# Moving a fused expert kernel's tiles by 64 bytes in on-chip memory

## The chip, the cores and the metric

One core of one Trainium2 chip runs the whole program. The metric is the device time in microseconds, the median of several runs; lower is better. PE is the matrix engine (its weight loads are listed as PEld), DVE the vector engine, ACT the scalar engine, POOL and SP issue most of the transfers. Each engine runs its own instruction stream and meets the others at semaphores.

## The reference

For 32 samples of 128 rows and 512 features, in float32, two residual layers follow each other. `w` (32 x 8) holds eight numbers per sample: the first layer mixes eight low-rank adapters by them, the second takes the one expert with the largest number.

```python
# layer 0
out = einsum('btc,oc->bto', x, W_base) + b_base
h = einsum('btc,erc->bter', x, As)                      # 8 adapters of rank 16
x = x + out + 2.0 * einsum('bter,eor,be->bto', h, Bs, w)
# layer 1, one expert per sample
e = argmax(w, axis=-1)
up = einsum('bsd,bhd->bsh', x, W_up[e]) + b_up[e]       # 512 -> 1024
gate = einsum('bsd,bhd->bsh', x, W_gate[e]) + b_gate[e]
x = x + einsum('bsh,bdh->bsd', silu(up) * gate, W_down[e]) + b_down[e]
```

## The kernel before

**Split operands.** Every float32 operand of a matmul is held as two float32r tiles, a high part (ACT copies and rounds it) and a low part (DVE subtracts). `product` (L951 to L953) then issues three matmuls into one accumulator: high x high, high x low, low x high. Each has a stationary tile of 128 x 128 and a moving tile of 128 x 512. In the trace the weight load of a matmul is the PEld row with the same line.

**Stage one.** Eight groups of four samples. The stationary tiles are slices of `l0_hi` and `l0_lo` (first layer's weights), the moving ones `x_hi` and `x_lo`, each read as four runs of 128 columns; then the low-rank part, `low_hi` and `low_lo`, is added. The result goes to a scratch in main memory, and in a second layout (`turned`) to `nat_scratch`, from where it returns as the residual.

**Stage two.** The samples are sorted by expert, and one sample after another runs: four quarters of `up` and `gate`, then, two samples later, `down`. Here the stationary tiles belong to the sample: `x_split_even` and `x_split_odd` (its input) and `hid_split` (its hidden row; `hid_tail` for the last two samples). The moving tiles are the expert's weights `w_hi` and `w_lo`, 24 blocks of 512 columns each. When the expert changes, chunks of the next one's weights come from main memory into `raw` and `raw_late`, ACT writes `w_hi` from them and DVE `w_lo` (L737, `w_lo<-raw,w_hi`). The hidden rows are turned by way of a scratch in main memory (`hid_scratch`); ACT writes the high part of `hid_split` (L509) and DVE the low part (L845).

**Addresses.** No allocator places the tiles. `place` puts each behind the last one, at a byte offset `at[0]` that is the same in all 128 partitions and is rounded up to a multiple of `ALIGN`, 128 bytes; other names lie over tiles that are no longer in use, at offsets counted from them (`over`, or `offset=`).

```python
def place(name, cols, dt=F32, offset=None, parts=P):
    if offset is None:
        offset = at[0]
        at[0] += (4 * cols + ALIGN - 1) // ALIGN * ALIGN
    return nc.alloc_sbuf_tensor_at(name, [parts, cols], dt, offset=offset)
```

The order is `w_hi`, `w_lo` (49,152 bytes each), `raw` (24,576), `bias` (20,480), four small tiles (128, 128, 384, 128), `x1_0` and `hidden` (2,048 each), `l0_hi`, `l0_lo` (12,288 each), `xg0`, `xg1` (8,192 each), `x_hi`, `x_lo` (8,192 each), `low`, `low_hi`, `low_lo` (2,048 each). `x_split_even` lies at the start of `xg0`, `x_split_odd` at that of `x_hi`, `hid_split` 8,192 bytes behind it, `hid_tail` at the start of `raw`. Only `l0_raw` and `warm` lie over `w_lo`.

Of the kernel before, what the change touches and what calls it, by code (L numbers as in the profile page):

```python
# [52 lines left out]
ALIGN = 128  # L53
# [15 lines left out]
def program(nc, x_t, cond_row, cond_t, l0_w, l0_b, l1_w, l1_b, out):  # L69
# [5 lines left out]
    with ExitStack() as ctx:  # L75
        at = [(nc.sbuf_base + ALIGN - 1) // ALIGN * ALIGN]
# [7 lines that stand above are left out]
# [13 lines left out]
        w_hi = place("w_hi", BLOCKS * N, F32R)  # L97
        w_lo_at = at[0]
        w_lo = place("w_lo", BLOCKS * N, F32R)
        raw_at = at[0]  # L100
        raw = place("raw", RING * CH)
        bias_at = at[0]
# [996 lines left out]
```

How the kernel before makes its waits and increments, by code:

```python
        @block.sync  # L223
# [16 lines left out]
            def load_x(g, n, stores):  # L240
                sp.wait_ge(x1_stored[n], 16 * stores)
                sp.wait_ge(turn_done, (g - XB + 1) * GS)
                sp.dma_start(xg[n][:, :], x_t[g]).then_inc(x_loaded[n], 16)
# [1 line left out]
            def store_turned(g):  # L246
                sp.wait_ge(turn_done, (g + 1) * GS)
                for i in range(NQ):
                    sp.dma_start(nat_dram[bass.ds(g * GS, GS), :, :, i].rearrange("s j b n -> b (s j) n"),
                                 turned[i * QUAD:(i + 1) * QUAD, :].rearrange("b (s j n) -> b (s j) n", s=GS, j=NQ))\
                      .then_inc(nat_stored, 16)
# [1 line left out]
            def wait_converted(c):  # L254
                ready, size, index = group_of(c, early_ready, mid_ready, down_ready)
                sp.wait_ge(ready, index + 1)
            for g in range(G - 1):
                store_turned(g)
                if g + XB < G:
                    load_x(g + XB, g % XB, g // XB + 1)
                if g == 0:
                    sp.wait_ge(table_ready, 1)
                    first = entry(sp, T_FIRST, 0, E - 1)
                for c in range(2 * g, min(2 * g + 2, CHUNKS)):
                    if c >= FIRST_RING:
# [13 lines left out]
            def store(s, n):  # L282
                sample = entry(sp, T_SAMPLE, s, B - 1)
                sp.wait_ge(result_ready, s + 1)
                sp.dma_start(out[bass.ds(sample, 1)].rearrange("a t d -> t (a d)"), result[n][:, :]).then_inc(stored[n], 16)
```

## Time and profile before

| | us |
|---|---|
| runs of the kernel, median of 3 | 665.62 (665.53 to 667.26) |
| the profiled execution, its own time | 666.53 |
| its span, first to last instruction | 664.8 |
| PE busy in the span | 658.4 |
| DVE, ACT, POOL busy in the span | 366.3, 299.7, 54.1 |

The span is what the trace covers; the execution's own time is 1.7 us longer. Matmuls are pipelined: the duration printed for one overlaps the next one's, so the distance between two starts says what one costs, not its duration.

### The profile page before, as it was taken

How to read it: one execution, taken by the hardware profiler on the slowest of the kernel's cores; microseconds unless marked ns; L12 is line 12 of the kernel's file. 1: busy time of each engine (PE TensorE's matmuls, PEld its weight loads, DVE VectorE, ACT ScalarE, POOL GpSimd, SP SyncE). 2: the span in 40 equal slices, each digit the busy share in tenths (PEclk: the TensorE clock that was granted, in tenths of full speed). 3: DMA queues.
4: the chain of work that ended last, by engine and by line, in shares of the span. 5: the costliest groups of instructions: out<-in, count | busy, mean ns of one | idle time of the engine just before them, and what ended most of it. 6: DMA issues, size and time to landing. Idle time of an engine off the chain costs nothing.

```text
span 664.8 us, 11219 instructions
## 1 busy us (share of the span) xinstructions
PE 658.4 (99%) x2888; PEld 541.5 (81%) x2888; DVE 366.3 (55%) x504; ACT 299.7 (45%) x433; POOL 54.1 (8%) x109
## 2 busy tenths in 40 slices
PE   9999999999999999999999999999999999999997
PEld 6888888888888888888888888888888887888885
DVE  4878887652357264736334736334648594635633
ACT  5232333322456364635335535336556674536532
POOL 0000000003002000300000300000313130100000
PEclk9999999999999999999999999999999999999999
DMA  8487988748978865885335884337879898843222
GB/s 285 130 252 252 313 265 253 210 132 267 314 235 270 286 189 174 280 269 176 110 110 188 291 275 146 110 110 223 286 260 384 279 370 295 267 152 118 96 95 95
DMA packets 78419, 146.49 MB, mean 220 GB/s; under 512 B 7105, under 2 KB 43074, under 8 KB 76482
## 3 DMA queue, kind: packets, MB, share of 16 engines
q1 hardware_dynamic: 59040, 82.79, 39.4%
q0 software_dynamic: 13888, 54.53, 24.2%
q10 hardware_dynamic: 5474, 9.00, 3.9%
q14 instruction: 14, 0.11, 0.1%
q8 instruction: 3, 0.05, 0.0%
HBM read 104.35 MB, written 41.94 MB: 220 GB/s over the span
## 4 chain that ended last, share of the span: by engine, by line
PE 91%; DMA 5%; DVE 1%; SPq 1%; issue 1%; ACT 0%; DVEq 0%
PE bank L951 31%; PE bank L952 30%; PE bank L953 30%; DMA row<-nat_scratch 2%; DMA hid_scratch<-late 1%; DMA l_raw<-l_w 1%; DMA last_hid_t<-hid_scratch 1%; DMA hid_scratch<-late_odd 0%; SPq L300 0%; DVE hidden L831 0%; DVE hid_tail L853 0%; DVE hid_split L845 0%; ACT hid_tail L516 0%; SPq L220 0%; DVE late L838 0%
## 5 line engine op out<-in xcount | busy, mean ns | idle before, releaser
L493 ACT ACTIVATE bank<-bias 128x512 f32 (+1 forms) x128 | 76.6, 600 | 100.2 <-DVE hidden L831 75.3
L951 PE MATMUL bank<-w_hi,x_split_even 128*128 128x512 f32 x256 | 99.7, 389 | 0.0
L953 PE MATMUL bank<-w_hi,x_split_even 128*128 128x512 f32 x256 | 99.6, 389 | 0.0
L952 PE MATMUL bank<-w_lo,x_split_even 128*128 128x512 f32 x256 | 99.6, 389 | 0.0
L951 PE MATMUL bank<-w_hi,x_split_odd 128*128 128x512 f32 x256 | 99.6, 389 | 0.0
L952 PE MATMUL bank<-w_lo,x_split_odd 128*128 128x512 f32 x256 | 99.6, 389 | 0.0
L953 PE MATMUL bank<-w_hi,x_split_odd 128*128 128x512 f32 x256 | 99.6, 389 | 0.0
L951 PE MATMUL bank<-w_hi,hid_split 128*128 128x512 f32 x240 | 93.5, 390 | 0.6 <-DVE hid_split L845 0.6
L953 PE MATMUL bank<-w_hi,hid_split 128*128 128x512 f32 x240 | 93.4, 389 | 0.0
L952 PE MATMUL bank<-w_lo,hid_split 128*128 128x512 f32 x240 | 93.4, 389 | 0.0
L509 ACT ACTIVATE hid_split<-late 128x1024 fp32r<-128x1024 f32 x30 | 31.8, 1061 | 130.8 <-PE bank L953 76.6
L831 DVE TENSOR_TENSOR hidden<-bank,early 128x512 f32<-128x512 f32 x64 | 44.0, 688 | 78.3 <-PE bank L953 78.3
L819 DVE TENSOR_TENSOR bank<-row,bias 128x512 f32<-128x512 f32 x32 | 22.4, 699 | 99.7 <-DMA row<-nat_scratch 88.1
L737 DVE TENSOR_TENSOR w_lo<-raw,w_hi 128x1024 fp32r<-128x1024 f32 x54 | 63.1, 1208 | 17.4 <-ACT w_hi L542 17.3
L951 PE MATMUL bank<-x_hi,l_hi 128*128 128x512 f32 x159 | 62.0, 390 | 0.1
L953 PE MATMUL bank<-x_hi,l_lo 128*128 128x512 f32 x159 | 61.9, 389 | 0.0
L952 PE MATMUL bank<-x_lo,l_hi 128*128 128x512 f32 x159 | 61.9, 389 | 0.0
L845 DVE TENSOR_TENSOR hid_split<-late,hid_split 128x1024 fp32r<-128x1024 f32 x30 | 36.6, 1221 | 37.2 <-ACT hid_split L509 37.2
L951 PEld LDWEIGHTS bank<-w_hi,x_split_even 128*128 128x128 f32 x256 | 48.1, 188 | 10.3 <-issue 0.3
L953 PEld LDWEIGHTS bank<-w_hi,x_split_odd 128*128 128x128 f32 x256 | 48.1, 188 | 10.0
L953 PEld LDWEIGHTS bank<-w_hi,x_split_even 128*128 128x128 f32 x256 | 48.1, 188 | 10.0
L951 PEld LDWEIGHTS bank<-w_hi,x_split_odd 128*128 128x128 f32 x256 | 48.1, 188 | 10.0
(118 smaller groups left out, 880.2 us busy)
## 6 DMA issues: line engine op xcount, KB each, us to landing
raw<-l_w POOLq DMA_DIRECT2D x42, 512.0 KB, 5.9
raw_late<-l_w POOLq DMA_DIRECT2D x42, 512.0 KB, 8.8
late<-hid_scratch SPq DMA_DIRECT2D x124, 128.0 KB, 3.0
nat_scratch<-turned SPq DMA_DIRECT2D x32, 256.0 KB, 4.9
bias<-l_b POOLq DMA_DIRECT2D x8, 1024.0 KB, 7.6
hid_scratch<-late SPq DMA_DIRECT2D x16, 512.0 KB, 4.0
row<-nat_scratch SPq DMA_DIRECT2D x32, 256.0 KB, 3.3
hid_scratch<-late_odd SPq DMA_DIRECT2D x16, 512.0 KB, 4.6
```

Source lines behind the costliest of these rows:

```text
L493: nc.scalar.activation(q_ps[q][:, :], bias[:, bass.ds((run % 2) * BIAS + q * N, N)], ACT.Copy).then_inc(q_seeded, 1)
L509: nc.scalar.activation(hid_hi[:, :].rearrange("p (k i a) -> p i k a", k=KH, i=NQ), hid_t[:, :].rearrange("p (i k a) -> p i k a", k=KH, i=N ...
L737: return nc.vector.tensor_tensor(lo, whole, hi.bitcast(F32), ALU.subtract)
L819: nc.vector.tensor_tensor(d_ps[n][:, :].rearrange("t (k i a) -> t k i a", k=KD, i=NQ), resid[:, :].rearrange("t (i k a) -> t k i a", k=KD, ...
L831: nc.vector.tensor_tensor(hidden[:, :], q_ps[2 * half + 1][:, :], act_up[:, :], ALU.mult).then_inc(h_ready, 1)
L845: nc.vector.tensor_tensor(hid_lo[:, :].rearrange(by_quad, k=KH, i=NQ), hid_t[:, :].rearrange("p (i k a) -> p i k a", k=KH, i=NQ), hid_hi[: ...
L951: nc.tensor.matmul(dst, still_hi, moving_hi, start=first and not onto, stop=False, skip_group_check=onto)
L952: nc.tensor.matmul(dst, still_hi, moving_lo, start=False, stop=False, skip_group_check=onto)
L953: return nc.tensor.matmul(dst, still_lo, moving_hi, start=False, stop=last, skip_group_check=onto)
```

## The change

One line is added behind the two tiles of split weights. It raises the running offset by half of `ALIGN`, 64 bytes, so every tile placed later, and every tile laid over one of those, begins 64 bytes further on. `w_hi`, `w_lo` and what lies over `w_lo` stay where they are. No instruction, transfer or wait is added, removed or reordered.

```diff
         w_hi = place("w_hi", BLOCKS * N, F32R)
         w_lo_at = at[0]
         w_lo = place("w_lo", BLOCKS * N, F32R)
+        at[0] += ALIGN // 2
         raw_at = at[0]
         raw = place("raw", RING * CH)
         bias_at = at[0]
```

## Rows read from the trace of the kernel before

**Rows 1.** The page's head: busy time and share of each engine; granted clock in 40 slices.
```profile
PE 658.4 (99%) x2888; PEld 541.5 (81%) x2888; DVE 366.3 (55%) x504; ACT 299.7 (45%) x433; POOL 54.1 (8%) x109
...
PEclk9999999999999999999999999999999999999999
```

**Rows 2.** The page's chain that ended last: share of the span by engine.
```profile
PE 91%; DMA 5%; DVE 1%; SPq 1%; issue 1%; ACT 0%; DVEq 0%
```

**Rows 3.** Groups by line and form, PE: out<-in, count | busy us, mean ns | idle before.
```profile
L951 PE MATMUL bank<-w_hi,x_split_even 128*128 128x512 f32 x256 | 99.7, 389 | 0.0
...
L951 PE MATMUL bank<-w_hi,hid_split 128*128 128x512 f32 x240 | 93.5, 390 | 0.6 <-DVE hid_split L845 0.6
...
L951 PE MATMUL bank<-x_hi,l_hi 128*128 128x512 f32 x159 | 62.0, 390 | 0.1
...
L951 PE MATMUL bank<-low_hi,l_hi 128*128 128x512 f32 x32 | 12.5, 389 | 0.0
...
L951 PE MATMUL bank<-w_hi,hid_tail 128*128 128x512 f32 x16 | 6.4, 401 | 0.9 <-DVE hid_tail L853 0.9
```

**Rows 4.** The same groups for the weight loads (PEld): busy us, mean ns | idle before.
```profile
L952 PEld LDWEIGHTS bank<-w_lo,x_split_even 128*128 128x128 f32 x256 | 48.1, 188 | 9.9
...
L952 PEld LDWEIGHTS bank<-w_lo,hid_split 128*128 128x128 f32 x240 | 45.1, 188 | 9.3
...
L952 PEld LDWEIGHTS bank<-x_lo,l_hi 128*128 128x128 f32 x159 | 29.9, 188 | 6.2
```

**Rows 5.** Timeline of PE at the start: start us, duration us, what.
```profile
5.49 0.63 PE L969 MATMUL bank<-x_hi,l_lo 128*128 128x512 f32 x1
5.92 0.63 PE L971 MATMUL bank<-x_lo,l_hi 128*128 128x512 f32 x1
```

**Rows 6.** Two stretches: length, busy (count) by engine, granted clock, DMA share, GB/s.
```profile
4.90:6.60 1.70, 1.65 (x4) 0.78 (x3) 1.27 (x2) 1.07 (x2) 0.00 (x0) 1.00 1.06 331
...
530.00:562.00 32.00, 31.39 (x139) 25.44 (x137) 21.43 (x24) 18.53 (x25) 6.88 (x13) 1.00 0.95 342
```

**Rows 7.** Timeline of PE in the last sample's product; left out are matmuls 3 to 10 and 12 to 23.
```profile
655.83 0.47 PE L951 MATMUL bank<-w_hi,hid_tail 128*128 128x512 f32 x1 [0.86 <-DVE hid_tail L853]
656.14 0.39 PE L952 MATMUL bank<-w_lo,hid_tail 128*128 128x512 f32 x1
...
658.22 0.39 PE L952 MATMUL bank<-w_lo,hid_tail 128*128 128x512 f32 x1
...
661.17 0.39 PE L953 MATMUL bank<-w_hi,hid_tail 128*128 128x512 f32 x1
```

**Rows 8.** Waits: engine, line, for whom: us in total, times, longest us.
```profile
DVE hidden L831 <- PE bank L953: 78.3, 37, 4.0
ACT hid_split L509 <- PE bank L953: 76.6, 22, 4.1
...
PE bank L951 <- DVE hid_tail L853: 0.9, 1, 0.9
PE bank L951 <- DVE hid_split L845: 0.6, 1, 0.6
```

**Rows 9.** Timeline of the weight loads at the start of the last product.
```profile
655.80 0.19 PEld L951 LDWEIGHTS bank<-w_hi,hid_tail 128*128 128x128 f32 x1 [1.25 <-issue]
655.91 0.19 PEld L952 LDWEIGHTS bank<-w_lo,hid_tail 128*128 128x128 f32 x1
```

**Rows 10.** Costliest groups on the page: the subtraction that makes w_lo from raw.
```profile
L737 DVE TENSOR_TENSOR w_lo<-raw,w_hi 128x1024 fp32r<-128x1024 f32 x54 | 63.1, 1208 | 17.4 <-ACT w_hi L542 17.3
```

**Rows 11.** The chain that ended last in order of time: start us, us, what.
```profile
532.83 9.94 DMA hid_scratch<-late
...
546.55 12.99 DMA row<-nat_scratch
...
645.38 3.10 DMA hid_scratch<-late_odd
...
649.81 3.58 DMA last_hid_t<-hid_scratch
```

## The prediction

> **What bounds the kernel.** I read the page's head first. PE is busy 99% of the span, every slice of the PE line and of the clock line is at its highest mark, and the chain that ended last lies on PE for 91% [rows 1, 2]. So time is the number of matmuls times the distance between two starts, plus a few stalls.
>
> The groups by line and form give the count. Stage two is w against x_split_even and x_split_odd (3 lines of 256 each, so 1536), w against hid_split (3 of 240, 720) and w against hid_tail (3 of 16, 48): 2304 matmuls. Stage one is x against l0 (3 of 159 and the 3 single ones of L967 to L971, 480) and low against l0 (3 of 32, 96): 576 [rows 3]. The 389 ns printed for a matmul is pipelined and no distance. The distance comes from the weight loads, of which there is one per matmul and whose busy and idle time together fill the stretch: (48.1 + 9.9) / 256 = 226.6 ns for w_lo with x_split_even, (45.1 + 9.3) / 240 = 226.7 ns with hid_split, (29.9 + 6.2) / 159 = 227.0 ns in stage one [rows 4]. I take 226.7 ns. Stage two is then 2304 x 226.7 = 522.3 us of the 664.8, stage one 130.6 us.
>
> Two more readings matter. First, what a matmul would need alone. At the start, before 6.68 us, the float32r matmuls of L969 and L971 begin 5.92 - 5.49 = 0.43 us apart [rows 5], the later ones 0.227. I read 0.43 as the lower clock level (1.2 GHz) by its pitch, though the window's clock column prints 1.00 there too [rows 6]; half of it, 213.5 ns, is what the moving stream alone takes at 2.4 GHz. The steady pitch is therefore 13.2 ns longer than the stream. I call that the excess; whether the two operands' reads make it is what this change asks. Second, after a stall the pitch is not at its steady value at once: in the last product the second matmul begins at 656.14 and the eleventh at 658.22, 2.08 / 9 = 231.1 ns each, and from there to 661.17 thirteen pitches of 226.9 ns [rows 7]. So PE can run 4.4 ns slower per matmul with the same operands.
>
> PE stalls in few places: 0.6 us on hid_split and 0.9 us on hid_tail are all that the waits name behind the warm-up [rows 8].
>
> **The change, part by part.** It executes nothing and removes nothing: no instruction, wait or DMA is added or moved. It adds 64 bytes to the addresses of everything placed behind w_lo. Every size placed there is a multiple of 128 bytes, so all of it stays at 64 modulo 128, and it moves together.
>
> Stage one: l0_hi, l0_lo, x_hi, x_lo, low_hi and low_lo all move, so stationary and moving tiles keep their difference. Cost 0, unless the absolute address matters; that would show in these 576 matmuls first.
>
> Stage two: w_hi and w_lo (moving) stay; x_split, hid_split and hid_tail (stationary) move. From the tile sizes, counted from w_hi, l0_hi lay at byte 148,224, x_split_even at 172,800, x_split_odd and x_hi at 189,184, hid_tail at 98,304. Modulo 512 the differences of stationary and moving tile were 0 in stage one, 256 for x_split and hid_split, 0 for hid_tail. The pitch is the same in all of them to 0.4 ns (and 226.9 ns in hid_tail behind its restart) [rows 4, 7]. So a difference of 256 bytes buys or costs nothing. No row has a difference that is not a multiple of 128, so 64 is not shown, and I bound it from both sides.
>
> Lower bound: the whole excess is collision and goes: 2304 x 13.2 = 30.4 us, to 635.2. Upper bound, by the nearest row where PE runs slower on such operands: the restart's 231.1 ns held for good, 2304 x 4.4 = 10.1 us, to 675.7. A row much farther off is the restart itself, 656.14 - 655.83 = 0.31 us between two starts where nothing is overlapped; held for good it would be 2304 x 83 = 191 us. I leave it out of the range, since a load that ran behind the stream instead of beside it is not a matter of 64 bytes.
>
> I take 0, for a reason in the rows. At a restart the first load begins at 655.80 and the second at 655.91 [rows 9], so a load is through with reading its 512 bytes (128 columns of 4 bytes) in 0.11 us: 4.7 bytes per ns. The moving stream reads 2048 bytes in 213 ns: 9.6 per ns, twice that. The steady load starts with its matmul, and while it runs the moving address gains some 500 bytes on it, about four times 128. The two pass through every difference modulo 128 whatever the first one was. If bytes equal modulo 128 collide, 64 bytes change when, not how often. Against this stands that the excess is the same to 0.4 ns everywhere, which is how a fixed meeting of two streams in step would look as well.
>
> The Trainium skill, "TensorE: Matmul & The Clock Gate", section "Step-by-step: what each phase is for", says that the moving operand and the weight load have independent read ports and that loading the next weights takes no read bandwidth from the running matmul. By that the sum is 0 and neither bound can come; by the excess of 13.2 ns read as theft the change could be worth the 30.4 us above. No row before the change decides between the two.
>
> ACT and DVE: their operands move too, partly (w_lo<-raw,w_hi gets inputs 64 bytes apart). I cost that at 0: DVE is busy 55% and ACT 45%, and both wait for PE, DVE 78.3 us before hidden and ACT 76.6 us before hid_split [rows 1, 8]. What it would cost without that cover: the 54 subtractions of 1208 ns that read raw wait 17.4 us themselves, 0.32 us each [rows 10]; one that grew by more would make w_lo late by the rest, and PE with it.
>
> DMA: most transfers now end or begin in tiles 64 bytes further on. Almost all of this is hidden behind PE. The one place where it is not: at 532.83 a store of hid_turned took 9.94 us to land, then at 546.55 a load of resid 12.99 us, while the DMA engines were 95% busy; hid_split was late, and the 0.6 us above is the stall it left [rows 6, 8, 11]. Each 1% on these 22.9 us is 0.23 us of stall. Lower bound 0, as no tile comes to lie on a rounder address than before; upper bound, a run of 512 bytes (the residual's rows are such, 128 floats) costs as if it were 64 bytes longer, 12.5%, 2.9 us. I take about 1%, near the lower end, since the weight chunks that fill that stretch move in runs of 4 KB (1024 floats): 0.3 us with the end of the kernel, where 3.10 and 3.58 us of hidden-state transfers also lie on the path [rows 11].
>
> Sum: 666.53 us for the profiled execution (1.7 us more than its span, 0.9 above the median of 665.62), plus 0 plus 0 plus 0.3. Against the median: 665.9 us.
>
> **Rivals.**
>
> A, faster: the excess is a meeting of the two reads that 64 bytes avoid. For it: 13.2 ns that no wait explains, the same to the fraction of a ns. Against it: the different speeds of the two reads. Whole excess 635.2 us; half of it 650.4. Decides as soon as the stage-two pitch falls by 0.9 ns (2 us / 2304).
>
> B, slower, the other side: the tiles were in the good position, and 64 bytes put the stationary read in the way of the moving one. For it: a pitch of 231 ns exists [rows 7]. Against it: no address in the kernel is known to cause it. 665.6 + 10.1 = 675.7 us. Decides from a pitch of 227.6 ns on.
>
> C, slower by DMA: transfers into tiles at odd multiples of 64 take longer, and the congested stretch hands it to PE. For it: the 95% in that stretch [rows 6]. At the upper bound of 12.5% the 22.9 us become 2.9 us longer, 668.5 us; decides from about 9%. The Trainium skill, "DMA: Bandwidth & Descriptors", section "How a descriptor splits into AXI transactions", says that a descriptor that does not start at a multiple of 256 bytes fetches from the boundary below and pays for the unused beats; as an estimate from that section, 512 bytes starting at 64 take 18 beats in place of 16. No row shows which multiple of 128 the tiles start at.
>
> D, the change does not do what it says: a size that is not a multiple of 128 behind w_lo would undo it. None is placed there, so I give it nothing.
>
> **How the numbers follow.** No effect on the pitch 0.54, A 0.19, B 0.18, C 0.09. About 0.3% (2 us) is what a measurement of this kernel can tell from no change; the first case falls inside it. So faster 0.19, same 0.54, slower 0.27. The range runs from half of A (650) to B with C on top (675.7 + 2.9, 679); beyond the low end I leave about half of A, 0.10, beyond the high end a B worse than the restart, 0.06. The likeliest case alone spans 664.5 to 667.5.
>
> **What would show it.** Busy and idle of the weight loads of L952 divided by their number: 226.7 ns in x_split and hid_split means no effect; 213 to 220 is A, 228 to 232 is B. Stage one is the control: 227.0 must stay; if it moves too, the absolute address counts and not the difference. C shows as a longer landing of row<-nat_scratch and a longer stall near 561 us with the pitch unchanged. The prediction is wrong if the pitch in stage two moves by 0.9 ns either way.

## The result: slower by 2.2%, and the profile after

| | before | after |
|---|---|---|
| median, us | 665.89 (4 runs, 665.53 to 667.26) | 680.48 (4 runs, 680.45 to 681.15) |
| span of the profiled execution, us | 664.8 | 678.8 |

The ratio is 1.022, with a 95% interval of 1.0208 to 1.0232. The forecast was 665.9 with a range of 650 to 679; the time lies 1.5 us above the range.

The new line shifts the numbers of all later ones by one: L951 to L953 are now L952 to L954. The page's head and its chain, answering to [rows 1, 2], show PE busy for 99% of the span at an unchanged granted clock, and the chain on PE for 98% in place of 91%:

```profile
PE 673.2 (99%) x2888; PEld 540.2 (80%) x2888; DVE 366.7 (54%) x504; ACT 299.6 (44%) x433; POOL 54.3 (8%) x109
...
PEclk9999999999999999999999999999999999999999
...
PE 98%; DMA 1%; DVE 0%; ACT 0%; SPq 0%; issue 0%; POOL 0%; POOLq 0%
```

The groups of weight loads, answering to [rows 4], show where the time went (busy us, mean ns of one | idle us before):

```profile
L953 PEld LDWEIGHTS bank<-w_lo,x_split_even 128*128 128x128 f32 x256 | 47.9, 187 | 11.8
...
L953 PEld LDWEIGHTS bank<-w_lo,hid_split 128*128 128x128 f32 x240 | 44.9, 187 | 11.1
...
L953 PEld LDWEIGHTS bank<-x_lo,l_hi 128*128 128x128 f32 x159 | 30.0, 189 | 6.2
```

The load itself takes 187 ns after 188; what grew is the idle time between two loads, from 9.9 to 11.8 us in 256 loads. Busy plus idle by the count is (47.9 + 11.8) / 256 = 233.2 ns in stage two with x_split and (44.9 + 11.1) / 240 = 233.3 with hid_split, against 226.6 and 226.7. Stage one, where both operands moved together, stays where it was ((30.0 + 6.2) / 159 = 227.7, the start of the kernel included; its timeline gives 226.8). 2304 matmuls by 6.65 ns are 15.3 us. The last product, answering to [rows 7], shows the same; from the second start (670.03) to the eleventh (672.12) are 232 ns each, and from there to the last 3.03 / 13 = 233 ns, so here it does not settle at 227 any more:

```profile
669.71 0.48 PE L952 MATMUL bank<-w_hi,hid_tail 128*128 128x512 f32 x1 [0.86 <-DVE hid_tail L854]
670.03 0.39 PE L953 MATMUL bank<-w_lo,hid_tail 128*128 128x512 f32 x1
...
672.12 0.39 PE L953 MATMUL bank<-w_lo,hid_tail 128*128 128x512 f32 x1
...
675.15 0.40 PE L954 MATMUL bank<-w_hi,hid_tail 128*128 128x512 f32 x1
```

The waits of PE, answering to [rows 8], have lost one line. The 0.6 us on hid_split near 561 us are gone, presumably because slower matmuls leave the transfers more time. 15.3 - 0.6 = 14.7; the spans differ by 14.0. The other 0.7 us are starts of the kernel before that lie too far apart: 0.3 us in the slow restart around that stall, and 0.2 us each at two hitches near 550 and 649 us, where two distances in a row are 0.28 to 0.33 us. The timeline after has none of the three.

```profile
PE bank L1007 <- POOL warm L350: 1.5, 1, 1.5
PE bank L952 <- DVE hid_tail L854: 0.9, 1, 0.9
```

### The profile page after: what moved, and what is told of

Its sections match the earlier page's. It is cut to its first block, busy times and chain, and to the rows that moved or that the text cites. A ratio compares the mean times of both kernels' runs of the same rounds, so it can differ in the third digit from the quotient of the medians.

```text
span 678.8 us, 11219 instructions
## 1 busy us (share of the span) xinstructions
PE 673.2 (99%) x2888; PEld 540.2 (80%) x2888; DVE 366.7 (54%) x504; ACT 299.6 (44%) x433; POOL 54.3 (8%) x109
## 4 chain that ended last, share of the span: by engine, by line
PE 98%; DMA 1%; DVE 0%; ACT 0%; SPq 0%; issue 0%; POOL 0%; POOLq 0%
PE bank L952 32%; PE bank L953 32%; PE bank L954 32%; DMA last_hid_t<-hid_scratch 1%; PE bank L1007 1%; DMA hid_scratch<-late_odd 0%; DVE hid_tail L854 0%; SPq L301 0%; ACT hid_tail L517 0%; DVE late_odd L839 0%; DVE hidden L832 0%; PE bank L968 0%; ACT row L531 0%; POOL warm L350 0%; PE bank L972 0%
## 5 line engine op out<-in xcount | busy, mean ns | idle before, releaser
L952 PE MATMUL bank<-w_hi,x_split_even 128*128 128x512 f32 x256 | 100.9, 394 | 0.0
L953 PE MATMUL bank<-w_lo,x_split_even 128*128 128x512 f32 x256 | 100.9, 394 | 0.0
L954 PE MATMUL bank<-w_hi,x_split_even 128*128 128x512 f32 x256 | 100.9, 394 | 0.0
L952 PE MATMUL bank<-w_hi,x_split_odd 128*128 128x512 f32 x256 | 100.9, 394 | 0.0
L953 PE MATMUL bank<-w_lo,x_split_odd 128*128 128x512 f32 x256 | 100.9, 394 | 0.0
L954 PE MATMUL bank<-w_hi,x_split_odd 128*128 128x512 f32 x256 | 100.9, 394 | 0.0
L954 PE MATMUL bank<-w_hi,hid_split 128*128 128x512 f32 x240 | 94.6, 394 | 0.0
L952 PE MATMUL bank<-w_hi,hid_split 128*128 128x512 f32 x240 | 94.6, 394 | 0.0
L953 PE MATMUL bank<-w_lo,hid_split 128*128 128x512 f32 x240 | 94.6, 394 | 0.0
L738 DVE TENSOR_TENSOR w_lo<-raw,w_hi 128x1024 fp32r<-128x1024 f32 x54 | 63.3, 1210 | 20.5 <-ACT w_hi L543 19.6
L952 PE MATMUL bank<-x_hi,l_hi 128*128 128x512 f32 x159 | 62.2, 391 | 0.0
L953 PE MATMUL bank<-x_lo,l_hi 128*128 128x512 f32 x159 | 61.9, 389 | 0.0
L954 PE MATMUL bank<-x_hi,l_lo 128*128 128x512 f32 x159 | 61.9, 389 | 0.0
L952 PEld LDWEIGHTS bank<-w_hi,x_split_odd 128*128 128x128 f32 x256 | 47.9, 187 | 11.9
L954 PEld LDWEIGHTS bank<-w_hi,x_split_odd 128*128 128x128 f32 x256 | 47.9, 187 | 11.9
L954 PEld LDWEIGHTS bank<-w_hi,x_split_even 128*128 128x128 f32 x256 | 47.9, 187 | 11.9
L952 PEld LDWEIGHTS bank<-w_hi,x_split_even 128*128 128x128 f32 x256 | 47.9, 187 | 11.9
```

Source lines behind the costliest of these rows:

```text
L738: return nc.vector.tensor_tensor(lo, whole, hi.bitcast(F32), ALU.subtract)
L952: nc.tensor.matmul(dst, still_hi, moving_hi, start=first and not onto, stop=False, skip_group_check=onto)
L953: nc.tensor.matmul(dst, still_hi, moving_lo, start=False, stop=False, skip_group_check=onto)
L954: return nc.tensor.matmul(dst, still_lo, moving_hi, start=False, stop=last, skip_group_check=onto)
```

## Experiments

Three theories stood at the start. By theory 1 the distance of stationary and moving tile sets the pitch, by theory 2 the absolute address of a tile, by theory 3 the traffic of transfers, ACT and DVE on the shifted tiles. A cycle below is 1 / 2.4 ns, the higher clock level: 226.7 ns are 544 cycles, 32 more than the 512 columns of the stream, and 233.3 ns are 560. "Mean of the starts" is the mean distance of neighbouring matmul starts of a group in the timeline, without those over 260 ns, which are stalls. No run watches the reads themselves; what the runs vary is addresses. The kernel before, run on the same chip as a version, took 668.85 us beside all64, l0_64, d32 and d96, 666.42 beside s_128_192_64, s_32_96_32, w_lo64 and lo_both64, 665.50 beside all128 and f_16_240_8, and 665.80 beside half0 and half64. All but all128 are single runs.

**all64 and all128: every tile moved, the weights too.**

```diff
-        at = [(nc.sbuf_base + ALIGN - 1) // ALIGN * ALIGN]
+        at = [(nc.sbuf_base + ALIGN - 1) // ALIGN * ALIGN + 64]      # all64
+        at = [(nc.sbuf_base + ALIGN - 1) // ALIGN * ALIGN + 128]     # all128
```

> Every tile begins at 64 modulo 128, the split weights too, so stationary and moving tiles lie 0 apart again. Theory 1 (the pitch is set by the distance of the two tiles modulo 128): 226.7 ns in both stages, 665.6 us within 2. Theory 2 (a tile at 64 modulo 128 is slow wherever the other one lies): 233.3 ns in stage two, 680 us. Theory 3 (transfers, ACT or DVE on shifted tiles disturb the reads of PE): near 680 us too, since those tiles stay shifted.

> Every tile, the split weights too, begins 128 bytes further on. Only the distance of stationary and moving tiles counts: 544 cycles, 226.7 ns in both stages, the same time as the kernel before within 0.3%. If the absolute address modulo 256 counted as well: 233.3 ns, 685 us. If the tiles that transfers, ACT and DVE use counted: something between.

Measured: all64 666.71 us; all128 666.98 us in 10 runs against 665.50, ratio 1.0028 (1.0006 to 1.0049), which is at the edge of what can be told apart and has no match in its pitch. Weight loads of all64, then of all128:

```profile
L952 PEld LDWEIGHTS bank<-w_lo,x_split_even 128*128 128x128 f32 x256 | 48.0, 188 | 9.9
...
L952 PEld LDWEIGHTS bank<-x_lo,l_hi 128*128 128x128 f32 x159 | 29.9, 188 | 6.1
```

```profile
L952 PEld LDWEIGHTS bank<-w_lo,x_split_even 128*128 128x128 f32 x256 | 48.0, 188 | 10.0
```

(48.0 + 9.9) / 256 = 226.2 ns and 226.6 ns: with the distance back at 0, the tiles may begin at 64 or 128. Theory 2 falls for these addresses, and so does theory 3 as far as it rests on where a transfer or a tile begins: in all64 every tile of the changed kernel is moved as there. One form of theory 3 is left, since all64 also brings w and raw, which ACT and DVE use together, back to the same distance. s_128_192_64 below settles it: there raw does not move against w, and the pitch of x_split_even is 233.1 ns all the same. Nor does the slow pitch of the changed kernel come and go with other work: within x_split and hid_split every single distance of two starts is 233 or 234 ns, though DVE is busy for only 54% of the span and ACT for 44%. What counts is the distance between the stationary and the moving tiles.

**l0_64: the stationary tiles of stage one alone, as I thought.**

```diff
+        at[0] += 64
         l0_at = at[0]
         l0_hi = place("l0_hi", L0W, F32R)
         l0_lo = place("l0_lo", L0W, F32R)
+        at[0] += -64 % ALIGN
         xg_at = at[0]
```

> Only l0_hi and l0_lo, the stationary tiles of stage one, are moved by 64 bytes; all else lies as before. Theory 1: 233.3 ns in stage one, 226.7 in stage two, 576 x 6.6 ns = 3.8 us more, 669.4 us. Theory 2: the same in stage one. Theory 3: no tile of stage two's traffic but raw_late moves, so 226.7 in both and 665.6 us.

Measured 681.78 us, which none expected. The second added line brought the tiles behind l0 back to a multiple of 128 and not to their old place, so x_split and hid_split lay 128 bytes further on. That was to be nothing, if 128 is the period. It is not:

```profile
L954 PEld LDWEIGHTS bank<-w_lo,x_split_even 128*128 128x128 f32 x256 | 48.0, 188 | 11.7
...
L954 PEld LDWEIGHTS bank<-w_lo,hid_tail 128*128 128x128 f32 x16 | 3.0, 188 | 0.6
```

(48.0 + 11.7) / 256 = 233.2 ns in stage two at a distance of 128, where the prediction counts modulo 128. hid_tail, which had not moved, has its old idle time. In the kernel before all distances were 0 or 256, never 128, so its rows could not show this. Stage one, at 64 - 128 = -64, that is 192 modulo 256, ran at 228.9 ns.

**d32 and d96: the same two edits with 32 and 96,** and the same slip: the edit for stage one pushed x_split, hid_split and x_hi on to 160 and 224, and stage one's own distance is 160 and 224 modulo 256 too.

```diff
+        at[0] += 32        # d96: 96
         raw_at = at[0]
...
+        at[0] += 32        # d96: 96
         l0_at = at[0]
...
+        at[0] += -32 % ALIGN        # d96: -96 % ALIGN
         xg_at = at[0]
```

> Stationary tiles lie 32 bytes behind the moving ones modulo 128, in both stages. Theory 1 in its graded form (the pitch takes the distance as columns of the moving stream, 4 bytes each at 2.4 GHz: 0 gave 544 cycles, 64 gave 560): 552 cycles, 230.0 ns, 675 us, or, if the sign is the other way, 536 or 568 cycles, 223.3 or 236.7 ns, 656 or 694 us. Theory 1 in a two-valued form (any distance but 0 collides): 233.3 ns in both stages, 684 us. Theory 2: as its straddling costs, between 226.7 and 233.3.

> Stationary tiles lie 96 bytes behind the moving ones modulo 128, in both stages. Graded form: 568 cycles, 236.7 ns, 694 us, or, a whole turn of 32 cycles less, 536 cycles, 223.3 ns, 656 us, faster than the kernel before; with the other sign 230.0 ns, 675 us. Two-valued form: 233.3 ns, 684 us. Theory 2: between 226.7 and 233.3.

Measured 684.30 and 684.66 us. Mean of the starts 233.3 ns in both stages of both. So they test 160 and 224 and agree with the two-valued form; the graded form has no place for two equal values.

**s_128_192_64 and s_32_96_32: three distances in one kernel,** with paddings counted modulo 256. To make room, the last small tile, one of the sorting, goes over a free part of bias.

```diff
+        at[0] += 128       # s_32_96_32: 160, and 128 ahead of l0_at
         xg_at = at[0]
...
+        at[0] += 64
         xs_at = at[0]
```

> Three distances in one kernel, stationary minus moving, modulo 256: x_split_even 128, x_split_odd and hid_split 192, stage one 64. If the rule is 256 and two-valued (equal starts 544 cycles, all else 560): 233.3 ns in all three, 665.6 + 2880 x 6.67 ns = 685 us. If the rule is 128, as the change words it: 226.7 in x_split_even, 233.3 in the others, 679 us. If each distance has its own pitch (stage one of l0_64 ran at 228.9 with 192): 228.9 in x_split_odd and hid_split, 233.3 in the others, 678 us.

> x_split_even 32, x_split_odd and hid_split 96, stage one 32 (modulo 256). Two-valued: 233.3 ns in all three, 685 us. Each distance its own pitch, graded by 4 bytes per column: 230.0 in x_split_even and stage one, 236.7 or 223.3 in the others.

Measured 677.53 and 685.64 us. Of s_128_192_64 the loads of one line of x_split_even (128) and of all three of x_split_odd (192):

```profile
L955 PEld LDWEIGHTS bank<-w_hi,x_split_odd 128*128 128x128 f32 x256 | 48.1, 188 | 9.7
...
L954 PEld LDWEIGHTS bank<-w_lo,x_split_even 128*128 128x128 f32 x256 | 48.1, 188 | 11.6
...
L954 PEld LDWEIGHTS bank<-w_lo,x_split_odd 128*128 128x128 f32 x256 | 48.1, 188 | 11.1
L953 PEld LDWEIGHTS bank<-w_hi,x_split_odd 128*128 128x128 f32 x256 | 48.1, 188 | 10.7
```

At 192 the three lines idle differently, and together they make (3 x 48.1 + 9.7 + 11.1 + 10.7) / 768 = 228.9 ns: what l0_64 showed in stage one with other tiles and a moving operand read in four runs. The two-valued form falls with 192. That each distance has its own pitch fits so far; f_16_240_8 will limit it.

**w_lo64 and lo_both64: which of the reads must agree.** In w_lo64 only w_lo moves (64 ahead of it, 192 behind it). In lo_both64 the low stationary parts of x_split and hid_split move too, so that a load and the stream it runs beside are always 0 apart, while a matmul's own two operands are 0, 192 and 64 apart in its three lines.

```diff
+        at[0] += 64
         w_lo_at = at[0]
         w_lo = place("w_lo", BLOCKS * N, F32R)
+        at[0] += 192
# lo_both64 besides: 256 bytes of room behind xg0, x_hi and x_lo (and a small sorting tile
# over a free part of bias), and in it
-        subtract(x1_split[n][:, D:2 * D], ...
+        subtract(x1_split[n][:, D + 16:2 * D + 16], ...
-        hid_hi, hid_lo = over(xs_at + 4 * 4 * D, "hid_split", [H, H], F32R)
+        hid_hi, = over(x_lo_at, "hid_split", [H], F32R)
+        hid_lo, = over(x_lo_at + 4 * H + 64, "hid_split_lo", [H], F32R)
```

> Only w_lo is moved by 64 bytes, w_hi and all stationary tiles lie 0 apart modulo 256. So one of three matmuls of stage two (the second line of product) has a moving tile 64 off. If each matmul pays for itself: 226.7 + 6.67 / 3 = 228.9 ns on average, 768 x 6.67 = 5.1 us more, 670.7 us. If one tile that is off spoils the rhythm of all: 233.3 ns, 681 us. If moving tiles do not count: 665.6 us.

> w_lo as in w_lo64, and the low parts of x_split and hid_split moved by 64 bytes too (their high parts stay). The load of the low stationary part runs beside the matmul on w_lo, so reads that run at the same time are always 0 apart: if those count, 226.7 ns, 665.6 us. By a matmul's own pair, the second line (high, w_lo) and the third (low, w_hi) are 64 off: 226.7 + 2 x 6.67 / 3 = 231.1 ns, 675.9 us.

Measured 677.16 and 675.10 us; mean of the starts in stage two 232.0 and 231.1 to 231.2 ns, stage one at 226.7 to 226.9 in both. The weight loads of lo_both64 by line:

```profile
L962 PEld LDWEIGHTS bank<-w_hi,x_split_even 128*128 128x128 f32 x256 | 48.1, 188 | 11.4
L960 PEld LDWEIGHTS bank<-w_hi,x_split_even 128*128 128x128 f32 x256 | 48.1, 188 | 11.2
L961 PEld LDWEIGHTS bank<-w_lo,x_split_even 128*128 128x128 f32 x256 | 48.1, 188 | 10.5
```

In w_lo64 one line of three has its own operands apart, by 192 (0 - 64, modulo 256). It costs 5.3 ns per matmul over all three lines, not a third of 6.67: their means are 232.5, 231.3 and 232.1 ns. And agreement of the reads that run at the same time is not enough (226.7 was to come, 231.1 came). 231.1 is what the sum over each matmul's own pair said, but only by pricing 192 like 64. With the pitches found at 192 (228.9) and 64 (233.3) the sum would be (226.7 + 228.9 + 233.3) / 3 = 229.6 ns here and (2 x 226.7 + 228.9) / 3 = 227.4 in w_lo64; 231.1 and 232.0 came. So the agreement in lo_both64 is luck, and the sum fails in both.

**f_16_240_8: distances finer than 32 bytes.** The stationary tiles are made 64 columns longer, and their contents begin 4, 60 and 2 columns in: stage one 16, x_split 240, hid_split 8. Room is made as in lo_both64.

```diff
-        x1_split_0, = over(xg_at, "x1_split_even", [2 * D], F32R)
+        x1_split_0 = View(over(xg_at, "x1_split_even", [2 * D + 64], F32R)[0], 60, 2 * D)
# View(tile, first, cols) adds first to every column; l0 and hid_split likewise
```

> Distances finer than 32 bytes, stationary minus moving modulo 256: stage one 16, x_split 240, hid_split 8. If a load and its stream meet in pieces of 32 or 64 bytes, a small distance stays in the piece: 226.7 ns. If each byte of distance shifts the rhythm, these are as bad as 32 and 224: 233.3 ns, 685 us. If the steady 544 cycles are not the floor, one of them lies below 226.7 ns (224 ns is the smallest distance of two starts seen behind a restart): down to 2304 x 2.7 ns = 6 us less.

Measured 677.00 us. The profiled execution has a stall near 175 us, in which PE sits idle for 2.4 us, and behind it six starts in a row are 0.43 us apart, the lower clock level by their pitch. Loads of x_split and of one line of stage one:

```profile
L967 PEld LDWEIGHTS bank<-w_lo,x_split_odd 128*128 128x128 f32 x256 | 48.1, 188 | 10.1
...
L967 PEld LDWEIGHTS bank<-w_lo,x_split_even 128*128 128x128 f32 x256 | 48.0, 188 | 10.4
L967 PEld LDWEIGHTS bank<-x_lo,l_both 128*128 128x128 f32 x159 | 30.5, 192 | 7.4
```

16 bytes are as bad as 64 (mean of the starts 233.3 ns), 8 bytes cost 4.1 ns, 240 (16 the other way) next to nothing: 226.8 in x_split_odd, 228.1 in x_split_even, though both lie at the same distance. (Modulo 512 they do not, 496 and 240.) x_split_even alone shows that this is not the reason: the first and the 46th start of one sample before the stall, and of one behind it, are

```profile
162.28 0.39 PE L966 MATMUL bank<-w_hi,x_split_even 128*128 128x512 f32 x1
...
172.47 0.39 PE L966 MATMUL bank<-w_hi,x_split_even 128*128 128x512 f32 x1
...
199.27 0.39 PE L966 MATMUL bank<-w_hi,x_split_even 128*128 128x512 f32 x1
...
209.55 0.39 PE L966 MATMUL bank<-w_hi,x_split_even 128*128 128x512 f32 x1
```

45 matmuls take 10.19 us in the one and 10.28 us in the other. Over whole samples the mean of the starts is 226.7 to 226.8 ns in its first two, which follow other x_split matmuls or stage one, and 228.3 ns in every later one; these follow hid_split. The same tile at the same address thus runs at two pitches in one execution, and the pitch is not a function of the distance alone. What ran before it seems to matter; x_split_odd, which follows hid_split as well, is back at 226.7 ns after two or three matmuls, and no run here takes the two apart. No distance gave a mean below 226.7 ns.

**half0 and half64: a weight load half as long.** In stage two each stationary tile is 64 columns wide, so these two leave out half of every sample's rows, and the matmul has 64 rows of output in place of 128.

```diff
-        f = slice(k * P, (k + 1) * P)
+        f = slice(k * P, k * P + P // 2)
-        got = product(q_ps[q][:, :], ...
+        got = product(q_ps[q][0:P // 2, :], ...      # in quarter, and the same in down
```

> The kernel before, but in stage two each stationary tile is 64 columns instead of 128 (half of a sample's rows are left out), so a weight load reads 256 bytes per partition instead of 512; the moving stream is the same. If the 32 cycles above the 512 of the stream come from the load's reads delaying the stream's: about half of them stay, 528 cycles, 220.0 ns in stage two, 650 us. If the chain load, then next start, sets the pitch: down to the stream, 213 to 216 ns, 637 us. If it is a turn-over per matmul that does not depend on the load's length: 226.7 ns, 665.6 us.

> The same cut in the changed kernel (stage two 64 bytes off). Reads that delay each other: the 48 cycles above the stream halve, 536 cycles, 223.3 ns, 658 us. The chain of load and start: 213 to 216 ns, no difference from half0. A turn-over that does not depend on the load's length: 233.3 ns, 680 us.

Measured 673.23 and 678.86 us. The first fence is half0, the second half64:

```profile
L952 PEld LDWEIGHTS bank<-w_lo,x_split_even 128*64 128x64 f32 x256 | 34.4, 134 | 23.9
L952 PEld LDWEIGHTS bank<-w_lo,x_split_odd 128*64 128x64 f32 x256 | 34.4, 134 | 23.9
L953 PEld LDWEIGHTS bank<-w_hi,x_split_even 128*64 128x64 f32 x256 | 34.3, 134 | 24.8
```

```profile
L953 PEld LDWEIGHTS bank<-w_lo,x_split_even 128*64 128x64 f32 x256 | 34.6, 135 | 24.9
```

All three readings of half0 miss, and of half64 only the third comes near (233.3 ns). A load is 54 ns shorter, and the matmuls come no sooner: mean of the starts 230.0 ns at distance 0, where they were 226.7 with the whole load, and 232.7 at 64. So the load's length is not what the matmul waits for, and its reads do not take time off the stream in proportion to their number, or half of the excess would have gone (unless the smaller output hides it, which no run tests).

What the runs show of the distance, stationary minus moving, modulo 256 bytes (full loads):

| distance | seen in | mean of the starts, ns |
|---|---|---|
| 0 | before, all64, all128; stage one of after, w_lo64, lo_both64 | 226.7 to 226.9 |
| 8 | hid_split of f_16_240_8 | 230.8 |
| 16 | stage one of f_16_240_8 | 233.3 |
| 32 | x_split_even and stage one of s_32_96_32; hid_tail of d32 | 233.4, 233.3; 233.1 |
| 64 | stage two of after; stage one of s_128_192_64 | 233.3 |
| 96 | x_split_odd, hid_split of s_32_96_32; hid_tail of d96 | 234.3, 234.2; 234.3 |
| 128 | stage two of l0_64; x_split_even of s_128_192_64 | 233.3, 233.1 |
| 160 | both stages of d32 | 233.3 |
| 192 | stage one of l0_64; x_split_odd, hid_split of s_128_192_64 | 228.9 to 229.0 |
| 224 | both stages of d96 | 233.3 |
| 240 | x_split_even, x_split_odd of f_16_240_8 | 228.1, 226.8 |

The table counts modulo 256 because three pairs that are 256 apart agree: 0 and 256 (the kernel before), 32 and 288 (s_32_96_32), 64 and 320 (hid_tail and x_split of after). The other rows hold one of their two distances alone, or, at 240, the pair above.

## Why the prediction was wrong, point by point

**What bounds the kernel** held. The time is the number of matmuls times their pitch; 2304 x 6.65 ns less the stall and the slow restarts is the whole difference.

**Stage one as control** held: both operands moved, and the pitch stayed.

**The step that failed is the 0 for stage two.** It rested on the two speeds: the moving stream passes the stationary read at twice its pace, so the first difference could not matter. In its place the runs show that the first difference does matter: 64 bytes moved the pitch from 226.7 to 233.3 ns, 15.3 us in 2304 matmuls. The speeds themselves were read well: in half0 64 columns fewer, 256 bytes, make the load 54 ns shorter, 4.7 bytes per ns as the prediction had it. What does not follow from them is that the excess adds up over the differences passed. half0 speaks against that too, since half the load removed none of the excess (230.0 ns in place of 226.7). The pitch before looked like a plain cost of 32 cycles, the same everywhere. In fact it was the best of eleven distances tried, and rows with distances of 0 and 256 alone could not say so. The prediction had named the other reading, "which is how a fixed meeting of two streams in step would look as well", and gave it too little weight; the runs fit a repeating rhythm of load and stream better, though no row shows a meeting.

**Rival B had the direction right and its size too small.** Its picture, that the stationary read gets in the way of the moving one, no row shows. It was priced by the restart's 231.1 ns [rows 7], 10.1 us; measured were 233.3 ns, 15.3 us. Restarts like that one were the only places in stage two of the trace before where the same matmuls ran out of their steady rhythm, and their pitch was near the typical one at other distances. A range whose high end was the restart's mean, with the price of C on top, had no room for a state a little worse than it.

**Rival A** fell: no distance gave less than 226.7 ns. **Rival C** did not show: near 561 us the stall is gone, and the median landing of row<-nat_scratch went from 3.3 to 3.1 us. The slower pitch could have hidden a longer transfer, but all64, with its tiles 64 bytes on as well and the old pitch, has the same 3.1 us and a stall of 0.4 us there in place of 0.6. **ACT and DVE at 0** held: the subtraction that makes w_lo from raw takes 1210 ns after 1208 [rows 10]. **Rival D** was rightly given nothing; the change does move the tiles as it says, but the period that it and the prediction count by, 128, is not the one that the runs show: a distance of 128 is as bad as 64, one of 256 as good as 0.

The Trainium skill, "TensorE: Matmul & The Clock Gate", section "Step-by-step: what each phase is for", says that the weight load and the moving operand have independent read ports, and that a load takes no read bandwidth from the running matmul. half0 agrees with it in that a load of half the length freed no time. The sum of 0 that the prediction drew from it did not come: the address of one operand against the other moved the pitch by 6.65 ns. The measurement decides, whatever part of the engine makes it so.

**What stays open.** Why the pitch depends on the distance, and which reads must agree, is not settled. lo_both64 rules out that the load and the stream beside it alone decide; w_lo64 rules out that each matmul pays for itself; x_split_even at 240 shows that the same tile at the same distance can run in two rhythms. That starts fall into a repeating rhythm (in half0 the distances 230, 235, 230, 224, 226 and 235 ns over and over), and that equal addresses modulo 256 let it be the shortest one seen, is a description and no cause. What happens inside the memory no row shows.

None of the versions beats the kernel before; all64 and all128 equal it in pitch.

## What to carry to other kernels

Where PE is busy throughout with a weight load per matmul, as here, read the distance of two starts against the columns streamed, and treat what lies above them as something that addresses can change: keep the distance between stationary and moving tiles at a multiple of 256 bytes, and test it by moving one of them before building on it. Other shapes and types were not run. A cost that looks constant in a trace is only constant over the cases that the trace holds; list those (here: 0 and 256 bytes) before calling it a fixed cost. When tiles are padded to try this, write down every tile's address after the edit; three of the first runs here tested other distances than meant.

## What the runs showed of the hardware that had not been expected

- One distance of 64 bytes costs 16 cycles of 544 in each float32r matmul of 128 x 512, 2.9%, with unchanged instructions, transfers and granted clock.
- The pitch takes the same value for the same distance in stages that differ in tiles and in the moving operand's layout (192: 228.9 ns in both), but not always: at 240 one tile ran at 226.7 ns in its first two samples and at 228.3 in the later ones.
- A weight load of 64 columns takes 134 ns in place of 188, and the matmuls behind it come later, 230.0 ns in place of 226.7.
- Moving w_lo alone by 64 bytes (w_lo64) slows all three lines of the product, also the two that do not read it, by 5.3 ns per matmul on average.
